# One load queue in order of use behind products of ones, the layer norm's affine in the turned copy, strided normalising on VectorE, and a new order of the stages

## What was changed

- The loads go out from one queue in the order of their use, the mLSTM weights in four pieces; only the small columns and the bias rows go on ScalarE's queue. Scratch for raw weights moves from the work buffer of the last sequence to the rotary buffers, so the last sequence's gates no longer wait for them.
- TensorE starts with 46 bf16 products of ones (128x128) whose result isn't used.
- The MLP norm's scale and bias are applied by ScalarE as it copies the turned tile out of PSUM (`affine_T`). The scaling of w1, the 24 one-column products for b1 and their additions go.
- `normalise` walks the channels as all even ones and then all odd ones, so neighbouring elements of an access are 8 bytes apart.
- The head outputs and the mLSTM projection are worked on in their PSUM bank, which is given back later.
- GpSimd makes the pick matrix from an 8-column one by a copy.
- All places in SLOTS and BANKS are new; the stages themselves stay.

```diff
...
-        "scale_weights": (None, (  4,), None, (  3,), None),
...
+        "picks": (None, None, None, (  1,), None),
+        "masks": (None, None, None, (  6,), None),
+        "scale_weights": (None, None, None, (  3,), None),
+        "scale_tables": (None, None, None, (  7,), None),
+        "split_biases": (None, None, ( 11,), None, None),
+        "fold_biases": ((  7,), None, (  9,), None, None),
...
-        "x_stats": (None, None, (  0,   6,   7,   4), (  1,   5,   7,   4), None),
-        "x_norm": (None, None, (  1,   9,  12,   8), None, None),
...
+        "x_stats": (None, None, (  0,   3,   6,   4), (  0,   4,   5,   2), None),
+        "x_norm": (None, None, (  1,  10,  13,   7), None, None),
+        "x_turn": ((  0,  10,  34,   6), (  0,   6,  17,   3), None, None, None),
...
+        def b1_of(l, half, k):
+            at = B1 + (2 * (l - 1) + half) * 3 + k
+            return cols[0:HB[k][1], at:at + 1]
...
-        lent = work[SEQS - 1]
-        w1_raw = lent[:, 0:DEPTH * 2 * HID].rearrange("p (l n) -> p l n", l=DEPTH)
-        at = DEPTH * 2 * HID
-        w_out_raw = lent[:, at:at + 4 * C].rearrange("p (k c) -> p k c", k=4)
-        at += 4 * C
-        tables = lent[:, at:at + NT * 4 * D].rearrange("p (t n) -> p t n", t=NT)
-        raw_end = at + NT * 4 * D + DEPTH * 2 * D
-        tables_at = at
-        at += NT * 4 * D
-        scales = lent[:, at:at + DEPTH * 2 * D].rearrange("p (l w d) -> p l w d", l=DEPTH, w=2)
-        lnb_w = kT[SEQS - 1]
+
         NB = HD + DEPTH * C
-        flat_th = th[SEQS - 1][:, :, :].rearrange("p t n -> p (t n)")
-        bias_n = flat_th[0:1, 0:NB]
-        bias_rest = qT[SEQS - 1][:, :, :].rearrange("p a t -> p (a t)")[0:1, 0:NB]
+        flat_prod, flat_sqr = ([t[:, :, :, :].rearrange("p u h d -> p (u h d)") for t in pair] for pair in (prod, sqr))
+        w_out_raw = flat_prod[0][:, 0:4 * C].rearrange("p (k c) -> p k c", k=4)
+        lnb_w = flat_prod[0][:, 4 * C:4 * C + 4 * P].rearrange("p (k c) -> p k c", k=4)
+        raw_rotary = flat_prod[1][:, 0:NT * 4 * D + DEPTH * 2 * D]
+        tables = raw_rotary[:, 0:NT * 4 * D].rearrange("p (t n) -> p t n", t=NT)
+        scales = raw_rotary[:, NT * 4 * D:].rearrange("p (l w d) -> p l w d", l=DEPTH, w=2)
+        bias_n, bias_rest = (t[0:1, 0:NB] for t in flat_sqr)
...
-                    once.wait(w1_ready, 1)
+                    once.wait(layer_loaded, 16 * 4)
...
-                    o = claim("b1")
-                    for l1 in range(DEPTH):
-                        for w in range(2):
-                            for k, (a, m) in enumerate(HB):
-                                c = (l1 * 2 + w) * 3 + k
-                                last = T.matmul(o.tile[0:m, c:c + 1], w1_raw[:, l1, w * HID + a:w * HID + a + m],
-                                                cols[:, LB + l1:LB + l1 + 1], start=True, stop=True)
-                    full(o, to_dve, last)
+
+
+                pe.wait_ge(ones_ready, 1)
+                for _ in range(46):
+                    T.matmul(banks[int(BANKS[0][0])].tile[:, 0:P], ones_bf[:, :], ones_bf[:, :], start=True, stop=True)
...
-                sp.dma_start(mw[:, 0:2, :], mlstm_w[:, 0:2, :]).then_inc(qk_loaded, 16)
+                sp.dma_start(mw[:, 0, :], mlstm_w[:, 0, :]).then_inc(q_loaded, 16)
+                sp.dma_start(mw[:, 1, :], mlstm_w[:, 1, :]).then_inc(k_loaded, 16)
                 load_x(1)
-                sp.dma_start(bias_n, bias_rows).then_inc(bias_loaded, 16)
+                sp.dma_start(mw[:, 2, :], mlstm_w[:, 2, :]).then_inc(v_loaded, 16)
+                sp.dma_start(mw[:, 3, :], mlstm_w[:, 3, :]).then_inc(o_loaded, 16)
                 load_x(2)
                 load_x(3)
                 sp.dma_start(w_out_raw, w_out_in).then_inc(raw_loaded, 16)
-                sp.dma_start(w1_raw, w1).then_inc(raw_loaded, 16)
-                sp.dma_start(lent[:, tables_at:raw_end], rotary).then_inc(raw_loaded, 16)
+                sp.dma_start(raw_rotary, rotary).then_inc(raw_loaded, 16)
                 sp.dma_start(wqkv_sb[:, :, :], wqkv).then_inc(layer_loaded, 16)
                 sp.dma_start(wo_sb[:, :, :, :], wo).then_inc(layer_loaded, 16)
+                sp.dma_start(w1_sb[:, :, :], w1).then_inc(layer_loaded, 16)
                 sp.dma_start(w2_sb[:, :, :, :], w2).then_inc(layer_loaded, 16)
...
-                    link(g.memset(pick[:, :, :], 0.0))
+                    link(g.memset(head_of[:, :], 0.0))
                     for part in range(3):
-                        ins = g.affine_select(out=pick[:, :, :], in_=pick[:, :, :], compare_op=ALU.not_equal, fill=1.0,
-                                              base=-32 * part, pattern=[[-1, H], [0, P]], channel_multiplier=1)
-                        if part < 2:
-                            link(ins)
-                    ins.then_inc(picks_ready, 1)
+                        link(g.affine_select(out=head_of[:, :], in_=head_of[:, :], compare_op=ALU.not_equal, fill=1.0,
+                                             base=-32 * part, pattern=[[-1, H]], channel_multiplier=1))
+                    g.tensor_copy(pick[:, :, :], head_of[:, :].unsqueeze(2).broadcast_to([P, H, P])).then_inc(picks_ready, 1)
...
+                def affine_T(b, l):
+                    use = made[b, l, "nT"][-1]
+                    once.wait(gates_loaded, 16)
+                    A.activation(nT[b][:, :], wait_full(use)[:, 0:SEQ], ACT.Identity, scale=cols[:, LG + l - 1:LG + l],
+                                 bias=cols[:, LB + l - 1:LB + l]).then_inc(use.free, 1)
...
-                def scale_w1(b, l):
-                    once.wait(raw_loaded, 16 * 3)
-                    once.wait(gates_loaded, 16)
-                    for l1 in range(DEPTH):
-                        ins = A.activation(w1_sb[:, l1, :], w1_raw[:, l1, :], ACT.Copy, scale=cols[:, LG + l1:LG + l1 + 1])
-                    ins.then_inc(w1_ready, 1)
...
                 act.dma_start(cols[:, :], small).then_inc(gates_loaded, 16)
-                act.dma_start(mw[:, 2:4, :], mlstm_w[:, 2:4, :]).then_inc(vo_loaded, 16)
+                act.dma_start(bias_n, bias_rows).then_inc(bias_loaded, 16)
...
-                    "mlp_in": normal_T,
+                    "mlp_in": affine_T,
...
                     dve.wait_ge(rstd_ready[b].sem, rstd_ready[b].next())
                     for t in range(NT):
-                        ins = V.tensor_scalar(dst[:, t, :], src[:, t, :], mv[b][:, t, 0:1], rstd[b][:, t:t + 1],
-                                              ALU.subtract, ALU.mult)
+
+                        to, of = (u[:, t, :].rearrange("p (c a) -> p a c", a=2) for u in (dst, src))
+                        ins = V.tensor_scalar(to, of, mv[b][:, t, 0:1], rstd[b][:, t:t + 1], ALU.subtract, ALU.mult)
...
-                    if b == SEQS - 1:
-
-                        once.wait(rot_tables_ready, 1)
-                        once.wait(w_out_ready, 1)
-                        once.wait(w1_ready, 1)
-                        wait_full(made["b1"][0])
...
-                    V.scalar_tensor_tensor(o, gate, 1.0, src[:, :, 0:D], ALU.add, ALU.mult).then_inc(v_step.sem, 1)
+                    V.scalar_tensor_tensor(src[:, :, 0:D], gate, 1.0, src[:, :, 0:D], ALU.add, ALU.mult).then_inc(v_step.sem, 1)
                     v_step.next()
                     link(V.reciprocal(rd, rd))
+                    link(V.scalar_tensor_tensor(o, src[:, :, 0:D], 0.5, rd.unsqueeze(2).broadcast_to([P, 4, D]), ALU.mult, ALU.mult))
                     dve.sem_inc(use.free, 1)
-                    link(V.scalar_tensor_tensor(o, o, 0.5, rd.unsqueeze(2).broadcast_to([P, 4, D]), ALU.mult, ALU.mult))
...
-                    link(V.tensor_tensor(nrm[b][:, :, :], wait_full(use)[:, 0:SEQ].rearrange("p (t c) -> p t c", t=NT),
-                                         out_bias[:, :].unsqueeze(1).broadcast_to([P, NT, C]), ALU.add))
+                    result = wait_full(use)[:, 0:SEQ].rearrange("p (t c) -> p t c", t=NT)
+                    link(V.tensor_tensor(result, result, out_bias[:, :].unsqueeze(1).broadcast_to([P, NT, C]), ALU.add))
+                    stats_of(b, result)
+
+                def mlstm_residual(b, l):
+                    use = made[b, l, "project"][0]
+                    result = use.tile[:, 0:SEQ].rearrange("p (t c) -> p t c", t=NT)
+                    normalise(b, result, result)
+                    link(V.tensor_tensor(x_in[b][:, :, :], result, x_in[b][:, :, :], ALU.add))
                     dve.sem_inc(use.free, 1)
-                    stats_of(b, nrm[b])
-
-                def mlstm_residual(b, l):
-                    normalise(b, nrm[b], nrm[b])
-                    link(V.tensor_tensor(x_in[b][:, :, :], nrm[b][:, :, :], x_in[b][:, :, :], ALU.add))
                     stats_of(b, x_in[b])
...
```

(114 more changed lines are left out.)

41 lines of the change are left out of this document (removed), and 118 rows, old and new, of the table SLOTS.

## The program it belongs to

```python
x = x + _layernorm(mlstm(_layernorm(x)))     # 8 heads of 64; gates i, f, o; W_out after a norm with ln_g, ln_b
# then y = x + _layernorm(ffn(_layernorm(x))), where ffn applies 2 layers of:
h = shift_token(x)                            # half of the channels come from the token before
q, k, v = split(h @ wqkv)                     # q, k: l2norm, scales, rotary with xpos
x = x + local_attention(q, k, v) @ wo         # windows of 64 tokens
h = shift_token(x)
mu = h.mean(-1, keepdims=True)
var = h.var(-1, keepdims=True)
h = (h - mu) / jnp.sqrt(var + 1e-05) * lg + lb
h = h @ w1 + b1
a, g = jnp.split(h, 2, axis=-1)
x = x + (a * gelu(g)) @ w2 + b2
```

## Where the time went without the edit

| what | value |
|---|---|
| median of three runs | 294.72 us (294.35 to 295.72) |
| the profiled execution's own time | 294.68 us |
| span of its slowest core | 291.8 us (cores 288.6 to 291.8) |
| mean granted clock of the cores | 0.981 to 0.995 |
| TensorE matmul busy | 251.4 us (86% of the span) |
| VectorE busy | 216.3 us (74%) |
| ScalarE busy | 189.0 us (65%) |
| GpSimd busy | 151.8 us (52%) |
| chain that ended last, by engine | VectorE 36%, TensorE 26%, issue 9%, ScalarE 9%, DMA 8% |
| loads from HBM | 5.45 MB, nearly all in the first 25 us |

### Profiler output for the unedited kernel

The page is one execution under the profiler, slowest core; times in us unless marked ns, Lnnn a source line. Parts: engine busy times, 40 slices in busy tenths (PEclk is TensorE's granted clock), DMA queues, the critical chain, the costliest instruction groups (busy, mean ns, idle before and its releaser), DMA issues.

```text
span 291.8 us, 6761 instructions; the slowest of 8 cores (288.6 to 291.8 us)
## 1 busy us (share of the span) xinstructions
PE 251.4 (86%) x2476; PEld 186.0 (64%) x2480; DVE 216.3 (74%) x498; ACT 189.0 (65%) x573; POOL 151.8 (52%) x176
## 2 busy tenths in 40 slices
PE   0797999988999949987879999979999898996991
PEld 0475668666856416466766886658657767796791
DVE  2858659889889988999877655988588376644665
ACT  1174595512492456897966989578989997882240
POOL 7448031301154485689765823758876768632212
PEclk9997999999999999999999999999999999998897
DMA  6980000000000002010000110200130000020101
GB/s 105 333 277 37 0 1 2 2 0 3 2 0 18 3 1 65 19 38 0 2 20 1 30 29 0 54 2 0 28 70 0 11 0 11 3 53 3 28 1 54
DMA packets 9859, 9.55 MB, mean 33 GB/s; under 512 B 5729, under 2 KB 7777, under 8 KB 9698
## 3 DMA queue, kind: packets, MB, share of 16 engines
q1 hardware_dynamic: 9538, 8.57, 11.7%
q10 hardware_dynamic: 288, 0.56, 0.5%
HBM read 5.45 MB, written 0.52 MB: 20 GB/s over the span
## 4 chain that ended last, share of the span: by engine, by line
DVE 36%; PE 26%; issue 9%; ACT 9%; DMA 8%; SPq 6%; POOL 5%; DVEq 1%; POOLq 0%; ACTq 0%
DVE prod L1223 8%; PE bank L557 5%; DMA work<-rotary_in 4%; ACT work L992 4%; DVE stats L1071 3%; DMA stream<-stream 3%; SPq L722 3%; PE bank L463 3%; DVE qT L1195 2%; DVE nrm L1084 2%; PE bank L622 2%; DVE nbias L1236 2%; PE bank L623 2%; PE bank L492 2%; PE bank L634 2%
## 5 line engine op out<-in xcount | busy, mean ns | idle before, releaser
L835 POOL TENSOR_TENSOR rotr<-prod 128x512 f32<-128x512 f32 x32 | 41.0, 1280 | 21.6 <-DVEq L1230 13.7
L557 PE MATMUL bank<-wqkv_sb,sT 128*128 128x512 f32 x96 | 46.3, 606 | 4.7 <-DVEq L1229 3.5
L992 ACT ACTIVATE work<-bank,nbias 128x128 f32<-128x128 f32 x128 | 45.2, 393 | 4.9 <-DVE nbias L1236 4.9
L1223 DVE TENSOR_TENSOR prod<-bank,rot 128x1024 f32<-128x1024 f32 x32 | 39.0, 1220 | 6.6 <-ACT sqr L964 3.2
L850 POOL TENSOR_TENSOR work<-work,rden 128x512 f32<-128x512 f32 x32 | 33.0, 1054 | 16.3 <-DVE rden L1249 16.1
L811 POOL TENSOR_SCALAR veps<-mv 128x2 f32<-128x2 f32 x28 | 6.1, 218 | 61.7 <-DVEq L1078 61.4
L842 POOL TENSOR_TENSOR rotr<-rotr,rs 128x1024 f32<-128x1024 f32 x16 | 30.4, 1901 | 4.5 <-ACT rs L975 2.9
L557 PEld LDWEIGHTS bank<-wqkv_sb,sT 128*128 128x128 f32 x96 | 16.5, 190 | 22.6 <-issue 10.9
L992 ACT ACTIVATION_READ_ACCUMULATOR work<-bank,nbias 128x1 f32 x128 | 29.9, 233 | 0.0
L1236 DVE TENSOR_REDUCE nbias<-bank 128x4 f32<-128x512 f32 x32 | 20.6, 678 | 6.5 <-PE bank L588 5.9
L812 POOL TENSOR_TENSOR rstd<-veps,minus_half 128x2 f32<-128x2 f32 x28 | 19.9, 712 | 2.3
(11 more groups left out here) (141 smaller groups left out, 626.7 us busy)
## 6 DMA issues: line engine op xcount, KB each, us to landing
work<-v SPq DMA_DIRECT2D x16, 128.0 KB, 2.3
wqkv_sb<-wqkv_in SPq DMA_DIRECT2D x1, 1536.0 KB, 12.3
stream<-stream SPq DMA_DIRECT2D x16, 56.0 KB, 2.1
work<-w_in SPq DMA_DIRECT2D x1, 682.0 KB, 8.2
x_in<-x SPq DMA_DIRECT2D x4, 128.0 KB, 8.9
mw<-mlstm_w_in ACTq DMA_DIRECT2D x1, 512.0 KB, 8.7
mw<-mlstm_w_in SPq DMA_DIRECT2D x1, 512.0 KB, 8.1
wo_sb<-wo_in SPq DMA_DIRECT2D x1, 512.0 KB, 11.0
```

Source lines behind the costliest of these rows:

```text
L557: T.matmul(use.tile[:, :], sT[b][:, t * P:(t + 1) * P], wqkv_sb[:, l - 1, w * HD:(w + 1) * HD], start=True, stop=True))
L835: link(g.tensor_tensor(added, straight_on, crossed[:, :, ::-1, :], ALU.add))
L992: ins = A.activation(probs[b][t][:, h, :], use.tile[:, j * P:(j + 1) * P], ACT.Exp, bias=nbias[b][:, t, h:h + 1], accum_out=rsum[b][:, t, ...
L1223: V.tensor_tensor(prod[w][:, :, :, :], src, tab, ALU.mult).then_inc(v_step.sem, 1)
```

## Forecast, written ahead of the run

TensorE, busy for 86% of the span, was taken to set the pace, with VectorE close behind. Gains of 6 us at the start and 2 us from normalising gave 294.7 - 8 = 286.7 us; predicted 286.5 us, range 280 to 295 us.

## On the chip

Run time went up by 3.1%.

The changed kernel takes 303.99 us (median of four runs, 302.67 to 306.71) against 294.6 us (294.35 to 295.72). The ratio is 1.031, with a 95% interval of 1.023 to 1.039: it is slower by 9.4 us. The ratio is taken over those executions in which the two dies ran alike.

The account below looks back on a forecast made before the run.

Parts of the forecast that it names:

- the new order I count as zero: All places in SLOTS and BANKS: the new order of stages was given no gain and no loss.
- the forecast of 286.5 us: Whole kernel: predicted time, range 280 to 295 us; chance of faster by over 0.5% 0.77, slower by over 0.5% 0.13.
- the 8 us counted: Whole kernel: total gain taken off 294.7 us, 6 us from the first 30 us and 2 us from VectorE's normalising.
- most of the chain of waits: Once the weights are in: VectorE close behind TensorE in busy time and on most of the chain.
- The start: First 30 us: savings of 3.5 + 1.9 + 1.6 + 1, about 8 us, of which 6 were counted because loads still hold back.
- the products for b1: First 30 us: TensorE's one-column products, 2.3 + 1.2 = 3.5 us, go entirely.
- the wait for the key copy: First 30 us: TensorE's 1.9 us wait for a key copy of VectorE should mostly go.
- The clock's term: 25 to 30 us: without the gap before it, about a third of 4.9 us at clock 0.66 is saved, 1.6 us.
- The normalising: VectorE, 128 columns: if strided access escapes GpSimd's slowing, 0.19 us saved at about 40 places, some 8 us; 2 us counted.
- 343 ns: Last stage: a 128-column normalisation with GpSimd nearly idle, against 535 ns while GpSimd is busy.
- Working in the banks: Head outputs from the PSUM bank: gain 0.1 us each at best, and hold the bank longer.
- The way to the slower side: Banks given back later at 16 head outputs make TensorE wait, 0.5 us each; 294.7 becomes about 298 us.

## Review

### Why the prediction was wrong

**The main cause.** The changed kernel is 9.4 us slower because TensorE's granted clock was lowered to 0.81 of full speed over long stretches, on 13 of 16 pairs of cores: in the profiled execution from about 107 us for 160 us or from about 217 us to the end. In the same four executions the cores that kept their clock took 290.0 us on average, those lowered late 296.7 us and those lowered early 301.1 us. It is the kernel and not the moment: on one chip two variants of it in the new order (without the products of ones, and with contiguous normalising) had 28 of 48 pairs lowered, the kernel before beside them 1 of 28. Fed with zeros for the input and the large weights, so that the same instructions ran in the same places, no pair of 40 was lowered and the kernel took 295.13 us beside 295.77 us for the kernel before (ratio 0.997, interval 0.993 to 1.000). At full clock the change is thus worth 0.7% at most and perhaps nothing, and the rest of the way to 1.031 is the clock. The page "TensorE: Matmul & The Clock Gate" of the Trainium skill, section Part 1, tells of a peak-current limiter that depends on the data and that all-zero operands don't trip. The 0 of 40 agrees.

**The step that failed: "the new order I count as zero", with a clock taken as 1.00 outside the start.** The sum took durations at full clock from a kernel in which only 5 of 152 pairs were ever lowered, and carried them over to another packing of the same products. It had no term for a clock that falls while TensorE is busy. The only clock in it was the one that falls after a pause, 0.66 between 25 and 30 us. As an estimate from the run with zeros, which was on another chip, some 10 us of the 17.5 us between the forecast of 286.5 us and the measured 304.0 us are this clock.

**The other 7.5 us are gains that never reached the end.** Of the 8 us counted, 0.6 us were left at full clock. VectorE was said to be on most of the chain of waits; its share was the largest, but 36%. The change took nothing off it: VectorE was busy for 216.3 to 218.3 us before and for 219.8 to 221.0 us after. With zeros, at full clock, it holds 42% of that chain on the slowest core and TensorE 15%. The new order itself makes VectorE slower: with VectorE's old code it is busy for 223.1 to 223.9 us in the new order and for 215.7 to 217.7 us in the old one.

**What brings the clock down is only partly settled.** It is not the products of ones: without them 15 of 24 pairs were lowered. It is not the strided normalising: without it 13 of 24. The order seems to have a part: with the old order and all of the new code 4 of 16 pairs were lowered, on the same chip, though another wait came in there that gave TensorE pauses of 9 us in all. In the three traces with a lowered clock the fall begins at one of two places, at 105 to 107 us or at 214 to 218 us. Both end a dense stretch, in which TensorE runs products, many of them full-width float32, without a gap.

With both stretches thinned by short products of ones no pair of 16 was lowered; with the first alone thinned, on the same chip, six of 24 showed the mean clock of a fall at the second. That points to the stretches themselves rather than to the load of the whole kernel, but it isn't shown: the counts are small (none of four executions against four of six), the kernel with both thinned also had 3.4 us more of added products, and nothing on that chip shows the first place untouched. Nor is it settled what in a stretch brings the clock down. The kernel before has a run of twelve projections' instructions without a gap (5.3 us at 210 us) at full clock. The new order with VectorE's old code has the same eight-instruction run as the changed kernel (3.7 us at 213 us), and only 2 of 24 pairs were lowered. Whether the order alone suffices, or the work in the banks is needed with it, stays open: that run was on the other chip, and no variant was measured on both.

**The start: right where it was looked at, wrong at the end.** I counted 6 us from the products for b1, the wait for the key copy and the clock. With the new loads and the lighter start in the old order, the first attention projection came 4.6 us earlier (87.7 instead of 92.3 us), but the kernel took 296.41 us beside 295.77 us (ratio 1.001): of 4.7 us of lead at 195 us, 1.2 us were left at the end. Part of that is the clock after a pause: from 266 to 276 us it was 0.66 there and 0.83 in the kernel before. In the new order the first value product came 6 us earlier (38.8 instead of 44.9 us), and between 84 and 104 us much of it was given back: TensorE was busy for 14.6 of 20 us, at a clock of 0.91, against 18.2 us at 1.00 before (1.6 us of this came back in the next 4 us, where the kernel before waits). The two windows (busy time of PE, PEld, DVE, ACT and POOL after the length, then clock, DMA share and GB/s), core 7 of the changed kernel

```profile
84.00:104.00 20.00, 14.64 (x132) 10.61 (x131) 18.42 (x34) 12.18 (x32) 10.57 (x11) 0.91 0.02 4
```

and core 7 of the kernel before:

```profile
84.00:104.00 20.00, 18.19 (x144) 10.64 (x142) 18.29 (x43) 8.34 (x17) 10.53 (x17) 1.00 0.04 7
```

VectorE is as busy in both (18.4 and 18.3 us). TensorE now waits for it, longest for a bank that the rotary product gives back (2.2 us). The clock's term, 1.6 us from a stretch at 0.66, failed too: that stretch didn't go but moved, to 8 to 12 us on core 3 (0.57) and into the window above (0.91 on average). Pairs that were never lowered have a mean clock of 0.98, no better than the 0.981 to 0.995 before.

**The normalising: the mechanism was wrong.** I expected the stride to save 0.19 us at 40 places. Strided and contiguous accesses took the same in the new order (609 and 607 ns, 793 and 790 ns) and in the old one (502 and 499 ns, 661 and 659 ns). The order made the difference, and the new one is the slower. That 343 ns were enough in the last stage had been read as the price of GpSimd's neighbourhood that a stride would avoid; it avoids nothing. What does overlap with these instructions in the new order wasn't isolated.

**Working in the banks: right in kind, too small in size.** The second product of the head outputs fell from 539 to 424 ns, the 0.1 us that was counted. Not counted was the normalising of the projection in its bank, which fell from 520 to 409 ns, and with the old order to 411 ns. In sum this work took about 3 us off VectorE: in the new order with contiguous normalising it was busy for 223.1 to 223.9 us without it and for 219.5 to 221.1 us with it. What that is worth in time at full clock wasn't measured: the new order without it took 1.008 of the time before, with it and zeros for the data 0.997, and the two runs differ in the data too. The way to the slower side that I named, banks held too long, is real but not what happened: with the old order it cost 9 us of waiting on a core, in the new order at most 2.4 us in one wait. Its sum was also off, since 16 waits of 0.5 us are 8 us, which leads back to 294.7 us and not to 298 us.

### What to carry to other kernels

Before comparing any two kernels on all cores, compare their granted clock core by core: cores of one execution that differ by 10 us at different clocks say more than any instruction row. A kernel whose TensorE is 86% busy may stand next to a limit that its next, tighter packing crosses, so an estimate for a new order needs the chance of that beside the sum of durations. Zeros for the data keep every instruction and take the lowered clock away, which gives the time at full clock; and a lead won at the start counts only if the waits at the end move too.

### What the runs showed of the hardware that was not expected

- The clock fell to 0.81 in pairs of cores, not in dies, and stayed there for nearly the same time: from 107 to 268 us on four cores of the changed kernel, and from 106 to 266 us on two cores of the variant with contiguous normalising. It came back while TensorE was busy for 3.98 of 4.00 us (266 to 270 us, core 3), so it didn't wait for a pause. Cores 0 and 7, which had fallen at 217 us, stayed at 0.81 over those same microseconds, as busy (6.00 of 6.00 us from 264 to 270 us). The Trainium skill, page "TensorE: Matmul & The Clock Gate", section Part 1, has the limiter hold while the load lasts. By busy time these traces don't bear that out; whether the current had dropped no run here shows.
- With zeros in x alone no early fall was left (0 of 20 pairs, against 11 of 48 in two variants with the given x on that chip), while half of the pairs still had a late one.
- An access with elements 8 bytes apart cost VectorE nothing in float32: 344 ns strided and 341 ns contiguous for 128 columns in the last stage.
- Normalising 128 columns of the projection inside its PSUM bank took 407 to 414 ns in either order of the stages. That of the MLP's input, from SBUF to SBUF, took 498 to 504 ns in the old order and 607 to 652 ns in the new one.
